# Attention with the scores formed by seven block products per tile pair in their own stage, and the probabilities kept in DRAM

**Profiler page.** The page is one execution under the profiler, slowest core; times in us unless marked ns, Lnnn a source line. Parts: engine busy times, 40 slices in busy tenths (PEclk is TensorE's granted clock), DMA queues, the critical chain, the costliest instruction groups (busy, mean ns, idle before and its releaser), DMA issues.

```text
span 1228.8 us, 16859 instructions; the slowest of 8 cores (1224.8 to 1228.8 us)
## 1 busy us (share of the span) xinstructions
PE 1208.0 (98%) x5708; PEld 558.9 (45%) x5822; DVE 706.7 (58%) x1239; ACT 273.6 (22%) x499; POOL 179.0 (15%) x125
## 2 busy tenths in 40 slices
PE   6999999999999999999999999999999999999998
PEld 4554444444444444444444444444444444444443
DVE  4458560887787876454545545455464554645554
ACT  3443333222212221121121211211212112112120
POOL 2332123766663100000000000000000000000000
PEclk9999999999999999999999999999999999999999
DMA  9999774476663544242442425434253342534424
GB/s 137 202 235 220 164 152 132 151 245 212 212 239 140 140 97 105 60 120 57 115 111 61 120 43 129 98 74 117 48 129 82 90 111 53 126 70 105 112 69 103
DMA packets 202324, 153.21 MB, mean 125 GB/s; under 512 B 170984, under 2 KB 173056, under 8 KB 201216
## 3 DMA queue, kind: packets, MB, share of 16 engines
q1 hardware_dynamic: 195424, 135.32, 43.8%
q0 software_dynamic: 5456, 8.39, 4.7%
q10 hardware_dynamic: 1360, 8.41, 1.9%
HBM read 76.60 MB, written 41.94 MB: 96 GB/s over the span
## 4 chain that ended last, share of the span: by engine, by line
PE 93%; DMA 3%; DVE 2%; issue 1%; ACT 0%; POOL 0%; SPq 0%; DVEq 0%; ACTq 0%; POOLq 0%
PE ring L1129 36%; PE po L1178 17%; PE pf L1178 13%; PE ring L965 6%; PE po L947 4%; PE pf L947 4%; PE ring L1056 2%; PE po L1084 2%; PE pf L1090 2%; PE po L1077 2%; PE pf L965 1%; PE po L1017 1%; DMA y<-x 1%; PE ring L936 1%; PE pf L1017 1%
## 5 line engine op out<-in xcount | busy, mean ns | idle before, releaser
L1129 PE MATMUL ring<-XT,gq 128*128 128x512 bf16 x1996 | 447.8, 379 | 2.7
L634 DVE TENSOR_REDUCE mx<-ring 128x1 f32<-128x512 f32 x256 | 176.4, 691 | 236.4 <-PE ring L1129 236.2
L1129 PEld LDWEIGHTS ring<-XT,gq 128*128 128x128 bf16 x2048 | 200.4, 98 | 241.6
L912 ACT ACTIVATE Et<-ring,ngm 128x1024 bf16<-128x1024 f32 x128 | 141.3, 1109 | 627.7 <-DVE ngm L647 627.7
L1178 PE MATMUL po<-V,PT 128*128 128x512 bf16 x505 | 115.2, 379 | 0.4
L1178 PE MATMUL po<-T,PT 128*128 128x512 bf16 x486 | 113.7, 379 | 0.5
L1178 PE MATMUL pf<-V,PT 128*128 128x512 bf16 x491 | 112.0, 379 | 0.3
L965 PE MATMUL ring<-XT,T 128*128 128x512 bf16 x438 | 100.6, 379 | 0.5
L1178 PEld LDWEIGHTS po<-V,PT 128*128 128x128 bf16 x512 | 50.1, 98 | 60.4
L1178 PEld LDWEIGHTS po<-T,PT 128*128 128x128 bf16 x496 | 48.5, 98 | 58.5
L1178 PEld LDWEIGHTS pf<-V,PT 128*128 128x128 bf16 x496 | 48.5, 98 | 58.5
(11 more groups left out here) (137 smaller groups left out, 1026.4 us busy)
## 6 DMA issues: line engine op xcount, KB each, us to landing
T<-x SPq DMA_DIRECT2D x30, 512.0 KB, 5.2
y<-y_scratch SPq DMA_DIRECT2D x30, 512.0 KB, 4.4
out<-y SPq DMA_DIRECT2D x30, 512.0 KB, 3.8
y<-x SPq DMA_DIRECT2D x26, 512.0 KB, 4.8
y_scratch<-y SPq DMA_DIRECT2D x18, 512.0 KB, 3.3
gq<-q_scratch SPq DMA_DIRECT2D x32, 256.0 KB, 2.9
q_scratch<-PT ACTq DMA_DIRECT2D x7, 1024.0 KB, 6.8
y_scratch<-T SPq DMA_DIRECT2D x14, 512.0 KB, 3.1
```

Of the source, the lines that this page charges most:

```text
L634: e.reduce_max(mx8[:, b:b + 1], bank[b % 4], axis=AX.X).then_inc(s_smx, 1)
L912: e.activation(Et[:, a:a + 1024], ring[:, 1024 * v:1024 * (v + 1)], AF.Exp, bias=ngm[:, h:h + 1], scale=SCALE, accum_out=r4[:, t % 2, 2 * ...
L1129: mm = e.matmul(bank[b], gq[:, t % 2, c, :], XT[:, c, tb * 512:(tb + 1) * 512], start=(c == 0), stop=(c == 7))
```

**Starting point.**

| | before |
|---|---|
| time, median of 3 runs | 1231.71 us (1231.49 to 1232.35) |
| span of the profiled execution, slowest core | 1228.8 us |
| spans of the 8 cores | 1224.8 to 1228.8 us |
| PE busy | 1208.0 us (98%) |
| DVE busy | 706.7 us (58%) |
| ACT busy | 273.6 us (22%) |
| POOL busy | 179.0 us (15%) |
| DMA | 153.21 MB, mean 125 GB/s |
| PE's share of the chain that ended last | 93% |

**Reference program.**

```python
xn = _layernorm(x, axis=-1)                      # x: (8, 4096, 1024) float32
# attention on xn, D = 1024
Q = xn @ W1 + b1
K = xn @ W2 + b2
V = xn @ W3 + b3
scores = jnp.einsum('bse,bte->bst', Q, K) * (1.0 / math.sqrt(1024))
attn = jax.nn.softmax(scores, axis=-1)
att = jnp.einsum('bst,bte->bse', attn, V) @ W4 + b4
# feed-forward on xn: W_real, W_imag are (512, 512), unfolded from G1, G2
out_real = x_real @ W_real.T - x_imag @ W_imag.T + bias_real
out_imag = x_real @ W_imag.T + x_imag @ W_real.T + bias_imag
result = x + att + jnp.concatenate([out_real, out_imag], axis=-1)
```

**Modification.** The scores get a stage of their own. For a pair of row tiles and 1024 keys (a block; there are 64) the two by two blocks of the query factor (two row tiles, two halves of the 1024 features) and of the keys (two halves of the features, two halves of 512 keys) are combined by seven products of 4 matmuls each, 28 matmuls, where 32 stood. The sums of key blocks are made once (`T1`, `T2`, `T4` and one in place in `XT`), those of the query blocks once for each pair, all by VectorE. The seven products lie in four banks. ScalarE copies two of the partial results to SBUF and VectorE one; four `tensor_tensor_reduce` operations of VectorE add such a copy to a bank and take the running maximum at the same time. ScalarE takes the exponentials of 128x1024 in turn with that, into ten slots of `Er`. GpSimd multiplies each slot by its factor, and a DMA stores it to `p_scratch` in DRAM.

After the 64 blocks comes the product with `V` for all 16 pairs, 112 matmuls each as before; the transposing DMAs now read `p_scratch` and write into the memory of `T1`, `T2` and `T4`, and the sums of the blocks of `V` lie in `XT`. The query factor is made wholly before the scores, with all 32 `layer` steps.

```diff
--- before.py
+++ after.py
-NF1 = 28
+NF1 = 29
+NG = 64
+NE = 10
...
+    p_d = nc.dram_tensor("p_scratch", [NT, 128, T], BF16, kind="Internal").ap()
...
-    PT = E(nc.sbuf_tensor("PT", [128, 5, 16, 128], BF16))
-    Et = E(nc.sbuf_tensor("Et", [128, 4096], BF16))
-    gq = E(nc.sbuf_tensor("gq", [128, 2, 8, 128], BF16))
-    y = E(nc.sbuf_tensor("y", [128, 2, D], F32))
+    Er = E(nc.sbuf_tensor("Er", [128, NE, 1024], BF16))
+    SN = E(nc.sbuf_tensor("SN", [128, 4, 512], F32))
+    GQ = E(nc.sbuf_tensor("GQ", [128, 2, 7, 512], BF16))
...
+    def roles(n):
+        first = (ring[:, 0:1024], ring[:, 1024:2048]) if n % 2 == 0 else (po[:, :], pf[:, :])
+        early, late = first if (n // 2) % 2 == 0 else first[::-1]
+        return (early, late, early[:, 512:1024], early[:, 0:512], late[:, 0:512],
+                late[:, 512:1024])
...
+    def slot(m, i):
+        return (T1, T2, T4)[i % 3][:, 8 * (m % 2) + 4 * (i // 3):8 * (m % 2) + 4 * (i // 3) + 4,
+                                   :].rearrange("p k n -> p (k n)")
...
+        def store_p(p, i0, i1):
+            for i in range(i0, i1):
+                n, t = 8 * p + i, 2 * p + i % 2
+                b = i // 2
+                e.wait_ge(s_nrm, n + 1)
+                e.dma_start(p_d[t][:, 1024 * b:1024 * (b + 1)], Er[:, n % NE, :]
+                            ).then_inc(d_pw[n % NE], 16)
+        def turn_p(m, i):
+            for n in (8 * m + 4 * (i % 2) + i // 2, 8 * m + 4 * (i % 2) + 2 + i // 2):
+                e.wait_ge(d_pw[n % NE], 16 * (n // NE + 1))
+            e.dma_start_transpose(slot3(m, i), p_d[2 * m + i // 2][:, 2048 * (i % 2):
+                                                                2048 * (i % 2 + 1)]
+                                  ).then_inc(d_p[4 * (m % 2) + i], 16)
...
+        for p in range(1, NP):
+            if p + 1 < NP:
+                e.wait_ge(s_m[4], 4 * p)
+                load_q(p + 1)
+            if p < NP - 1:
+                store_p(p - 1, 0, 8)
+        store_p(NP - 2, 0, 2)
+        e.wait_ge(s_m[4], NG - 3)
+        turn_p(0, 0)
+        store_p(NP - 2, 2, 3)
+        turn_p(0, 1)
+        store_p(NP - 2, 3, 4)
+        turn_p(0, 2)
+        store_p(NP - 2, 4, 5)
+        e.wait_ge(s_m[4], NG - 2)
+        turn_p(0, 3)
+        store_p(NP - 2, 5, 8)
+        e.wait_ge(s_m[4], NG)
+        for k in range(4):
+            e.wait_ge(d_ys[k], 16 * (NT // 4))
+        load_y(0)
+        load_y(1)
+        for m in range(NP):
             if m >= 1:
-                e.wait_ge(d_out[0], 16 * m)
-            if m >= 0:
-                if m == 0:
-                    stored(NT - 2)
-                load_y(2 * m)
-                if m >= 1:
-                    e.wait_ge(s_yh, m)
-                    store_out(2 * m - 1)
-                    e.wait_ge(d_out[1], 16 * m)
-                else:
-                    stored(NT - 1)
-                load_y(2 * m + 1)
-            if p == 0:
-                store_y(NF1)
-                stored(NF1)
-                load_x(NF1 + 2)
-            e.wait_ge(s_smm, NTB * (2 * p) + NTB)
-            if p + 1 < NP:
-                load_q(2 * p + 2)
-            if p == 0:
-                store_y(NF1 + 1)
-            turn_p(2 * p, 0)
-            turn_p(2 * p, 1)
-            if p == 0:
-                stored(NF1 + 1)
-                load_x(NF1 + 3)
-                store_y(NF1 + 2)
-            e.wait_ge(s_smm, NTB * (2 * p + 1) + NTB)
-            if p + 1 < NP:
-                load_q(2 * p + 3)
-            else:
-                load_y(NT - 2)
-                load_y(NT - 1)
-            if p == 0:
-                store_y(NF1 + 3)
-            if p == NP - 1:
-                turn_p(2 * p + 1, 0)
-                turn_p(2 * p + 1, 1)
-            if m >= 0:
-                e.wait_ge(s_yf, m + 1)
+                e.wait_ge(s_vp, 7 * m)
+            if m + 1 < NP:
+                for i in range(4):
+                    turn_p(m + 1, i)
+            if m >= 1:
+                e.wait_ge(s_yh, m)
+                store_out(2 * m - 1)
+            if m + 1 < NP:
+                for t in (2 * m + 2, 2 * m + 3):
+                    if m >= 1:
+                        e.wait_ge(d_out[t % 4], 16 * ((m + 1) // 2))
+                    load_y(t)
+            if m == 0:
+                store_p(NP - 1, 0, 8)
...
+        for p in range(NP):
+            e.wait_ge(s_fct, p + 1)
+            for i in range(8):
+                n = 8 * p + i
+                blk = Er[:, n % NE, :]
+                e.tensor_scalar(blk, blk, fct[:, p % 2, i % 2, i // 2:i // 2 + 1], None,
+                                ALU.mult).then_inc(s_nrm, 1)
...
+        def query_sum(p, i):
+            s = p % 2
+            if i == 0:
+                e.wait_ge(d_q[s], 16 * (p // 2 + 1))
+                if p == 1:
+                    e.wait_ge(s_k1, NT)
+                elif p >= 2:
+                    e.wait_ge(s_m[4], 4 * (p - 1))
+                e.tensor_add(GQ[:, s, 4, :], GQ[:, s, 2, :], GQ[:, s, 3, :]).then_inc(s_gs, 1)
+            elif i == 1:
+                e.wait_ge(s_gs, 4 * p + 1)
+                e.tensor_sub(GQ[:, s, 2, :], GQ[:, s, 0, :], GQ[:, s, 2, :]).then_inc(s_gs, 1)
+            elif i == 2:
+                e.wait_ge(s_gs, 4 * p + 1)
+                e.tensor_sub(GQ[:, s, 5, :], GQ[:, s, 4, :], GQ[:, s, 0, :]).then_inc(s_gs, 1)
+            else:
+                e.wait_ge(s_gs, 4 * p + 3)
+                e.tensor_sub(GQ[:, s, 6, :], GQ[:, s, 1, :], GQ[:, s, 5, :]).then_inc(s_gs, 1)
...
+        def first_max(n):
+            e.wait_ge(s_m[1], n + 1)
+            if n == 0:
+                e.wait_ge(d_qs, 16 * NGRP)
+            else:
+                e.wait_ge(s_c11, n)
+            e.tensor_copy(sn1, roles(n)[2]).then_inc(s_sn1, 1)
+
+        def sum_11(n):
+            e.wait_ge(s_m[2], n + 1)
+            e.wait_ge(s_sn1, n + 1)
+            if n % 4:
+                e.wait_ge(s_c12, n)
+            e.tensor_tensor_reduce(roles(n)[4], roles(n)[4], sn1, 1.0,
+                                   mx[:, 0:1] if n % 4 else -3.0e38, ALU.add, ALU.max,
+                                   mab[:, 0:1]).then_inc(s_c11, 1)
+
+        def sum_12(n):
+            e.wait_ge(s_sn4, n + 1)
+            e.wait_ge(s_c11, n + 1)
+            e.tensor_tensor_reduce(roles(n)[5], roles(n)[5], sn4, 1.0, mab[:, 0:1],
+                                   ALU.add, ALU.max, mx[:, 0:1]).then_inc(s_c12, 1)
+
+        def sum_22(n):
+            e.wait_ge(s_sn4, n + 1)
+            if n % 4:
+                e.wait_ge(s_c21, n)
+            e.tensor_tensor_reduce(roles(n)[2], roles(n)[3], sn4, 1.0,
+                                   mx[:, 1:2] if n % 4 else -3.0e38, ALU.add, ALU.max,
+                                   mab[:, 1:2]).then_inc(s_c22, 1)
+
+        def sum_21(n):
+            e.wait_ge(s_m[4], n + 1)
+            e.wait_ge(s_sn2, n + 1)
+            e.wait_ge(s_c22, n + 1)
+            e.tensor_tensor_reduce(roles(n)[3], roles(n)[3], sn2[n % 2], 1.0, mab[:, 1:2],
+                                   ALU.add, ALU.max, mx[:, 1:2]).then_inc(s_c21, 1)
+
+        def running_max(n):
+            p, b = divmod(n, 4)
+            e.wait_ge(s_c12, n + 1)
+            e.wait_ge(s_c21, n + 1)
+            e.tensor_add(mxr, mx, rrow[:, 2 * p:2 * p + 2]).then_inc(s_mxr, 1)
+            e.wait_ge(s_mxr, n + 1)
+            if n == 0:
+                e.wait_ge(s_rrow, NT + 1)
+            if p >= 2:
+                e.wait_ge(s_f, 2 * (p - 1))
+            e.scalar_tensor_tensor(ngm[:, p % 2, :, b], mxr, -SCALE, srr[:, 2 * p:2 * p + 2],
+                                   ALU.mult, ALU.add).then_inc(s_ngm, 1)
+
+        def factors(p):
+            q = p % 2
+            e.wait_ge(s_f, 2 * p + 2)
+            e.wait_ge(s_ex0, 4 * p + 4)
+            e.wait_ge(s_ex1, 4 * p + 4)
+            e.tensor_mul(fr[:, q], fx[:, q], r4[:, q]).then_inc(s_fcs, 1)
+            e.wait_ge(s_fcs, 3 * p + 1)
+            e.reduce_sum(s2v, fr[:, q], axis=AX.X).then_inc(s_fcs, 1)
+            e.wait_ge(s_fcs, 3 * p + 2)
+            e.reciprocal(rinv, s2v).then_inc(s_fcs, 1)
+            e.wait_ge(s_fcs, 3 * p + 3)
+            if p >= 2:
+                e.wait_ge(s_nrm, 8 * (p - 1))
+            e.tensor_tensor(fct[:, q], fx[:, q], rinv.unsqueeze(2).broadcast_to([128, 2, 4]),
+                            ALU.mult).then_inc(s_fct, 1)
...
-        def block_max(t, b):
-            e.wait_ge(s_smm, NTB * t + b + 1)
-            e.reduce_max(mx8[:, b:b + 1], bank[b % 4], axis=AX.X).then_inc(s_smx, 1)
...
-            for h in range(2):
-                hs = slice(2048 * h, 2048 * (h + 1))
-                e.tensor_scalar_mul(Et[:, hs], Et[:, hs], rrv[:, h:h + 1]).then_inc(s_nrm, 1)
...
+        def sums_132(m):
+            k = 4 * (m % 2)
+            e.wait_ge(d_p[k + 2], 16 * (m // 2 + 1))
+            e.wait_ge(d_p[k + 3], 16 * (m // 2 + 1))
+            e.tensor_add(slot(m, 4), slot(m, 2), slot(m, 3)).then_inc(s_s1, 1)
```

(295 more changed lines are left out.)

414 lines of the change are left out of this document (125 added, 289 removed).

**Predicted.** TensorE was taken to bound the last stage, at 0.216 us a matmul. The sum was 1231.7 - 55 + 10 + 6 + 5 + 4 = 1202 us, 8 times in 10 between 1182 and 1236; faster 0.83.

**Outcome.** Run time went up by 4.5%.

| | before | after |
|---|---|---|
| time, median | 1231.60 us (1230.57 to 1232.35) | 1285.03 us (1283.54 to 1294.02) |
| span, slowest core | 1228.8 us | 1282.0 us |
| median span of the 8 cores | 1226.8 us | 1276.2 us |
| POOL busy | 179.0 us (15%) | 546.0 us (43%) |
| DVE busy | 706.7 us (58%) | 763.6 us (60%) |

The ratio is 1.045, 95% interval 1.0413 to 1.0486: the change makes the kernel slower by 53 us, where 30 us less was forecast.

What follows compares the result with a forecast made beforehand.

Steps and rivals of the forecast that it cites:

- The gain: Score matmuls on TensorE: 28 of every 32 remain, so 256 of 2048 go at 0.216 us each, 55 us less.
- whether the others keep up: Score stage: against a 6.05 us block of 28 matmuls, ScalarE has 3.6 us of work and VectorE about 5 us.
- The tight chain: Block's last product, ScalarE copy 0.69, VectorE add 0.69 plus 0.08, against TensorE's 1.73 us: 0.15 us stall, 10 us in 64.
- The layer steps at the end: Last layer steps, before the scores: they run with no other work beside VectorE's adds, costing 6 us.
- Where the scores end: Score-to-value seam: VectorE must sum blocks of V and of the probabilities ahead of the products, costing 5 us.
- The value stage: Four transposes of 4.4 us fit a pair's 24.2 us at DMA share 0.36; 4 us of waits.
- The way to a slower kernel: Score stage: fused add-and-maximum takes 1.0 to 1.1 us, not 0.77; blocks of 7.0 us, about 1245 us; slower 0.14.

**Why the prediction was wrong: the sum left out GpSimd and took the chain behind ScalarE's copy too small.**

**Main cause.** GpSimd's multiplication of the probabilities takes 2.84 us for each 128x1024, 22.7 us for a pair of row tiles whose scores need 24.2 us of TensorE. It can start only when the pair's factors are known, and ScalarE can write only into ten slots that come free behind it; so the score stage goes at 6.86 us a block and not 6.05. Where the scores end, the last pair's eight multiplications and their stores stand ahead of the third pair's transposes in SyncE's order, and TensorE stands still for 17.3 us in the second value pair. With the multiplication cut to 64 of 1024 columns the kernel took 1244.5 us and not 1285.0, and the standstill 6.4 us. These 40 us are the largest part of the 103 us that the changed kernel loses against 0.216 us a matmul, but not all: without them it would still be 13 us slower than before. They hold both the waits for slots and what GpSimd adds to VectorE's two small operations that give the maximum (0.07 to 0.08 us to each on average); no run parts the two.

**The gain was read rightly.** 256 of 2048 score matmuls fall away, 55 us. With GpSimd's cost and the chain below both cut, 28 matmuls took 6.05 us, 464 in 100 us at the full clock.

**The step that failed: whether the others keep up.** The prediction added up ScalarE's and VectorE's work for a block, 3.6 and about 5 us, and these came out (3.5 and 4.9 us in the kernel after, of 6.7 us a block in that window). It gave GpSimd none, without a reason, though the diff hands it 128 multiplications. The trace of before has no row of this form; its nearest takes 1.19 to 1.42 us, with a float32 input and two operations (two of its three groups):

```profile
L427 POOL TENSOR_SCALAR Et<-T,rstd,nmr 128x1024 bf16<-128x1024 f32 x16 | 19.1, 1193 | 52.8 <-DVE nmr L475 41.7 <-DMA XT<-Et 11.1
L427 POOL TENSOR_SCALAR Et<-y,rstd,nmr 128x1024 bf16<-128x1024 f32 x8 | 11.3, 1418 | 33.7 <-DMA XT<-Et 21.7 <-DVE nmr L475 12.0
```

By these rows GpSimd would have been well inside 24.2 us. The one-operation form took 2.84 us. So a term was missing, and the nearest row would have understated it by half or more. Giving the work to VectorE brought 1253.1 us (ratio to before 1.018, 1.0159 to 1.0198), the two-operation form on GpSimd 1266.3 us.

**The tight chain: right mechanism, wrong size.** After the last product of a block ScalarE copies it and VectorE adds it, while TensorE has two products, 1.73 us, before it needs the result. The forecast took 0.15 us of stall a block, 10 us in all. The chain's parts were sized about right (copy 0.60 us, add-and-maximum 0.76 us, plus 0.14 us for its maximum), yet with GpSimd's cost cut the third product started 0.35 us late, with hand-overs of 0.15 to 0.2 us each; with the chain cut on top of GpSimd's cost the block fell from 6.38 to 6.05 us and the kernel from 1244.5 to 1223.6 us, 21 us. With GpSimd slow the same cut gave 9 us (one execution, 1275.7 us): two limits in a row, where the nearer hides most of the other.

**The layer steps at the end: about right, but only half of that seam.** For the last layer steps, with nothing beside VectorE's adds, 6 us were forecast, and 7.2 us were found up to the first score matmul. The first eight blocks lost another 10.9 us that the sum did not have: VectorE comes to them with key sums still to make. With GpSimd's cost and the chain cut they took 53.7 us, and with the key sums cut to 64 of 512 columns as well 48.6 us, near the 47.5 us of their 220 matmuls.

**Where the scores end: wrong cause.** 5 us were forecast for VectorE's sums of blocks of V and of the probabilities ahead of the products. Measured were 9.8 us in the first value pair and 19.0 in the second, 12.8 and 7.5 with GpSimd's cost cut. Cutting the sums of V to 64 of 512 columns changed nothing there (33.5 and 33.9 us for the rest of the first pair); those of the probabilities, 1.2 us each, were not cut. The first pair waits for its rows of y: the load can be issued only when the last score matmul has read the keys whose memory it takes, behind stores and transposes, and it landed 10.2 us later. The second waits for the third pair's transposes, as said above.

**The value stage: 7 us in 13 pairs, 4 forecast.** The forecast had four transposes fit into a pair's 24.2 us with few waits. They do, but with less room than it took: DMA share 0.83 against 0.36, and a transpose 6.9 us from issue to landing in the stretch from 900 us on, against 4.4 us. The profile of the kernel after, its DMA issues from 900 to 1250 us (count, median us to landing):

```profile
XT<-y_scratch SPq DMA_DIRECT2D x28, 512.0 KB, 4.7
T<-p_scratch SPq DMA_TRANSPOSE x56, 6.9
```

A pair took 24.75 us and not 24.2. From 927 us on TensorE waited nine times, up to 1.8 us and 11.4 us in all on the slowest core, for VectorE's adds behind the next pair's sums, the same order as in the second pair. Whether the source in DRAM or the denser schedule makes the transposes slower was not tried.

**The way to a slower kernel named the side and missed the cause.** As the strongest way to the other side, the forecast let VectorE's fused add-and-maximum take 1.0 to 1.1 us. It took 0.76 us, 0.07 us over the plain add of 128x512, with 0.14 us more for its maximum. Its figures do not add up either: four such operations 0.3 us longer lift VectorE from about 5 to 6.3 us a block and not over 6.7, and with 64 blocks of 7.0 us and the other terms as they were the sum is 1253 us and not 1245.

**What the loss says of the design.** Before, TensorE's value matmuls lay between the half rows of scores, and everyone else's work for a half row had some 6 us to hide in. After, the scores stand alone, and a block has 6.05 us. The run with both limits cut was only 8 us faster than before and not 55, as 7.7 + 6.2 + 2.5 us around the start and the end of the score stage and 12.8 + 6.7 + 7.0 us in the value stage stayed lost, 43 us together (medians of its eight cores). That the old interleaving would have hidden these or GpSimd's work is argued and was not measured.

**What to carry to other kernels.**

Add up every engine that the diff gives work to, GpSimd too, in the stage where it works, and not only the engines that the page before shows busy. Where work is handed over by a ring of slots, price the loop (last input, factor, all multiplications, store, free slot) and what is left of it when the stage ends, not only the busy time. When two limits stand close together, taking one away shows only the distance to the next; cut both before you say what either costs.

**What the runs showed of the hardware.**

GpSimd's `tensor_scalar` on 128x1024 bf16, in place, takes 2.84 us with one operation and 1.12 us with two (multiply, then add 0.0). The second form moves the same bytes and does more arithmetic, so neither bytes nor arithmetic set the cost of the first. Why is open.

While GpSimd ran the fast form, VectorE's operations on 128x2 with both inputs in SBUF took 0.83 and 0.92 us in place of 0.16, and those with one input in PSUM were unchanged at 0.76. That is how the Trainium skill, "SBUF — State Buffer", section "SBUF: two separate sides", has it: VectorE with two SBUF inputs and a GpSimd operation that reads SBUF share one port pair, and whichever comes second waits until the other has ended. The trace agrees: each of the two is longer by less than one GpSimd operation of 1.12 us. In the kernel after the first of the two averages 0.26 us, against 0.16 us with GpSimd's work cut to 64 columns. But the wait did not last for the whole of a 2.84 us multiplication there: of 264 such operations of VectorE that began while one ran (470 to 780 us, all cores), 173 kept 0.16 us and none took over 1.12 us. There the measurement decides.

The long standstills also cost clock: after 17.3 us of waiting the granted clock was 0.62 in the next 6 us, and 16 matmuls took 5.69 us in place of 3.62.
